# Slots of a tile taken in pairs from the ninth on

### What is the reference?

```python
h = relu(layernorm(x))
e = leaky_relu(h @ a[:F] + (h @ a[F:]).T, 0.2)
U = softmax(where(adj > 0, e, NEG_INF), axis=1)
prop_u = U @ h
rowsum = sum(U * 0.5 * U, axis=1)
feat = ...                 # from h, prop_u and rowsum, shrunk by 1e-6
pu = U @ feat
out = ...                  # from pu, feat, h0, rowsum
return x + out
```

### What was edited?

The weights in `SLOTW` for slots 9 to 16 become 2, 0, 2, 0, ..., so that a count above 8 is rounded up to an even one. From the ninth slot on there is one branch for two slots, in place of one for each slot and one for each group of four. GpSimd's gathers use the same helper as the other two engines, with the first four slots ahead of it.

```diff
+    KP2 = 8
...
+            late = SLOTW[:, KP2 + 1:KC - 1].rearrange("p (a b) -> p a b", b=2)
+            nc.gpsimd.memset(late[:, :, 0], 2.0)
+            nc.gpsimd.memset(late[:, :, 1], 0.0)
             nc.gpsimd.memset(SLOTW[:, KC - 1:KC], float(2 - KC))
...
+            def begin(k):
+                pool.indirect_dma_start(out=g[:, k, 0:w], out_offset=None, in_=table,
+                                        in_offset=bass.IndirectOffsetOnAxis(ap=ids[:, k:k + 1], axis=0),
+                                        **limit).then_inc(arrived, 16)
+
             def one(k):
                 with pool.If(slots > k + 1):
-                    pool.indirect_dma_start(out=g[:, k, 0:w], out_offset=None, in_=table,
-                                            in_offset=bass.IndirectOffsetOnAxis(ap=ids[:, k:k + 1], axis=0),
-                                            **limit).then_inc(arrived, 16)
-
-            def some(k):
-                for i in range(k, k + KG):
-                    one(i)
-                if k + KG < KR:
-                    with pool.If(slots > k + KG + 1):
-                        some(k + KG)
-            some(0)
+                    begin(k)
+
+            for k in range(KG):
+                one(k)
+            other_slots(pool, slots, begin)
...
         def other_slots(eng, slots, do):
 
-            def some(k):
+            def pairs(k):
                 with eng.If(slots > k + 1):
-                    for i in range(k, k + KG):
-                        if i == k:
-                            do(i)
-                        else:
-                            with eng.If(slots > i + 1):
-                                do(i)
-                    if k + KG < KR:
-                        some(k + KG)
-            some(KG)
+                    do(k)
+                    do(k + 1)
+                    if k + 2 < KR:
+                        pairs(k + 2)
+
+            with eng.If(slots > KG + 1):
+                do(KG)
+                for i in range(KG + 1, KP2):
+                    with eng.If(slots > i + 1):
+                        do(i)
+                pairs(KP2)
```

### What did one profiled run look like?

One profiled execution on the slowest core, in us unless ns is written; L12 is line 12 of the kernel. 1 busy time (PEld: TensorE's weight loads), 2 busy tenths in 40 slices (PEclk: granted clock), 3 DMA queues, 4 the chain that ended last, 5 costly groups with the idle time before them and its releaser, 6 DMA issues. The chain is left out here.

```text
span 1433.0 us, 27792 instructions
## 1 busy us (share of the span) xinstructions
PE 938.2 (65%) x3561; PEld 568.2 (40%) x3625; DVE 934.5 (65%) x5220; ACT 861.2 (60%) x1832; POOL 587.4 (41%) x644
## 2 busy tenths in 40 slices
PE   2545677777776766666777777677525655666766
PEld 2531244444444333333333333333314544544444
DVE  7765657777778878888888888887831222334454
ACT  4674567788888888888888888887321221211111
POOL 1004344443433323331222221221247777777775
PEclk9985688789889999999788787787556787888898
DMA  6989897889999999999999999993244566677886
GB/s 175 354 311 330 300 372 291 315 335 372 371 358 374 370 371 382 378 372 387 377 357 377 366 360 376 365 371 142 62 132 138 154 172 184 202 219 223 249 261 206
DMA packets 151678, 423.05 MB, mean 295 GB/s; under 512 B 30861, under 2 KB 113435, under 8 KB 135254
## 3 DMA queue, kind: packets, MB, share of 16 engines
q1 hardware_dynamic: 121484, 344.80, 65.1%
q0 software_dynamic: 30160, 77.90, 17.7%
HBM read 397.12 MB, written 33.90 MB: 301 GB/s over the span
## 5 line engine op out<-in xcount | busy, mean ns | idle before, releaser
L301 ACT ACTIVATE SG<-W,ABOVE 128x4096 bf16<-128x4096 f32 x126 | 467.0, 3706 | 68.3 <-DVE cnt L931 56.7
L613 POOL DMA_INDIRECT R<-haug_d,IDS x228 | 230.3, 1010 | 624.0 <-issue 624.0
L313 PE MATMUL TP<-SG,FOLD 128*128 128x512 bf16 x948 | 290.3, 441 | 4.7 <-issue 1.5
L655 ACT ACTIVATE DG<-ident,WSR 128x128 f32<-128x128 f32 x228 | 75.0, 391 | 305.4 <-PE ACC L669 285.7
L664 PE MATMUL ACC<-R,DG 128*128 128x256 f32 x538 | 191.2, 507 | 0.0
L1578 DVE SCALAR_TENSOR_TENSOR W<-ACC,SELF,W 128x256 f32<-128x256 f32 x63 | 30.5, 484 | 245.1 <-PE ACC L669 241.0
L663 PE MATMUL ACC<-XHO,ZB 128*128 128x256 bf16 x127 | 40.2, 316 | 208.3 <-ACTq L657 74.9
L313 PEld LDWEIGHTS TP<-SG,FOLD 128*128 128x128 bf16 x1008 | 113.2, 121 | 113.6 <-issue 52.6
L664 PEld LDWEIGHTS ACC<-R,DG 128*128 128x128 f32 x538 | 125.9, 250 | 22.1 <-issue 0.2
L613 POOL DMA_INDIRECT R<-feat_d,IDR x115 | 110.3, 959 | 35.1 <-issue 32.9
L613 POOL DMA_INDIRECT W<-feat_d,IDR x113 | 108.3, 959 | 34.4 <-issue 32.6
(11 more groups left out here) (282 smaller groups left out, 2249.8 us busy)
## 6 DMA issues: line engine op xcount, KB each, us to landing
W<-in_adj_dram SPq DMA_DIRECT2D x128, 2048.0 KB, 10.6
haug_d<-R POOLq DMA_DIRECT2D x8, 1056.0 KB, 9.8
HTS<-haug_d SPq DMA_DIRECT2D x64, 132.0 KB
R<-in_x_dram SPq DMA_DIRECT2D x8, 1024.0 KB, 6.6
feat_d<-FTS SPq DMA_DIRECT2D x64, 128.0 KB, 1.7
W<-in_x_dram SPq DMA_DIRECT2D x64, 128.0 KB
W<-in_L_gnn_h_dram SPq DMA_DIRECT2D x64, 128.0 KB
W<-feat_d SPq DMA_DIRECT2D x64, 128.0 KB
```

The source lines that it names most:

```text
L301: nc.scalar.activation(SG[:, u, half(h)], W2[:, u, half(h)], ACT.Sign, scale=2.0 ** 100, bias=ABOVE[:], accum_out=DEG[:, u, h:h + 1]).then ...
L313: nc.tensor.matmul(KP[u], FOLD[:, b], SG[:, u, b * FW:(b + 1) * FW], start=False, stop=False)
L613: pool.indirect_dma_start(out=g[:, k, 0:w], out_offset=None, in_=table, in_offset=bass.IndirectOffsetOnAxis(ap=ids[:, k:k + 1], axis=0), * ...
L655: nc.scalar.mul(DG[:, u, k], ident[:], weights[:, k:k + 1])
```

### How long did it take before?

| | before |
|---|---|
| median of 3 runs | 1428.6 us |
| time of the profiled execution | 1434.62 us |
| its span in the profile | 1433.0 us |
| PE busy | 938.2 us (65%) |
| DVE busy | 934.5 us (65%) |
| ACT busy | 861.2 us (60%) |
| POOL busy | 587.4 us (41%) |
| DMA mean | 295 GB/s |

### What was expected?

The prediction took GpSimd's gathers to bound the second pass. It summed 1428.6 + 2.5 (second pass) + 0.7 (first-pass gather) - 0.3 (branches) = 1431.5 us, range 1429.6 to 1433.3 us.

### Did it help?

New time over old: 1.0031, so close to no change.

| | before | after |
|---|---|---|
| median, 22 runs each | 1431.03 us | 1435.19 us |
| range of the runs | 1427.19 to 1437.23 us | 1429.80 to 1440.92 us |
| profiled execution | 1434.62 us | 1427.67 us |
| its span | 1433.0 us | 1426.1 us |
| gathers of slots, first and second pass | 228 and 228 | 230 and 230 |

The ratio is 1.0031, with a 95% interval of 1.0019 to 1.0043: 4.4 us slower (2.7 to 6.2). The profiled execution of the changed kernel is faster than all 22 runs in the table, and 7 us shorter than the profiled one before, so the two spans can't be set against each other; the parts of the trace that repeat can.

What follows compares the result with a forecast made beforehand.

Steps and rivals of the forecast that it cites:

- The second pass: GpSimd's gathers, one after the other with a period of 1.254 us: two more gathers on the path, 2.5 us more.
- The counts of slots: Read from gather starts: 15, 12, 10 and 9 slots for tiles 1 to 4, later tiles at most 8.
- The first pass: One extra gather may pass through, 0 to 1.3 us, taken as 0.7 us; saved branches give back 0.3 us.
- the extra diagonal on ScalarE: ScalarE, tiles 1 and 4: 0.39 us in each of the two tiles, half of it perhaps visible.
- VectorE's two long waits for a tail: Early tiles of the first pass: waits up to 8.5 us for a tail's landing, most likely for tiles 1 and 2.
- the slack that the prediction gave it: First pass, tile 4: slack, as VectorE's two waits were taken to be most likely for tiles 1 and 2.
- The saved branches: 12 fewer a pass on ScalarE and TensorE: about 1.5 us in the first pass, mostly off the path, counted as 0.3 us.
- the price of a branch: ScalarE: 28.8 us of issue gaps before 228 diagonals, 0.13 us each.
- The way to a faster kernel that the prediction named: First pass: branches and shorter code count on all engines, 3 to 5 us, giving about 1426.5 us; faster at 0.10.

### Why was the prediction right in direction and outside its range?

The main cause: rounding a count up above the eighth slot gives tiles 1 and 4, of 15 and 9 slots, one slot more each in both passes, and the branches that go gain nothing that shows. The rounding alone, with the old branches, took 1435.71 us against 1429.75 us (ratio 1.0033, 1.0018 to 1.0047); the whole change took 1435.19 us against 1431.03 us (1.0031, 1.0019 to 1.0043). TensorE's clock is no rival: its granted mean was 0.829 of full speed in the profiled execution before and 0.832 in the one after.

**The second pass: right.** The prediction read that GpSimd's gathers follow one another there from end to end, 0.95 us and a gap of 0.30 us, and put 2 x 1.25 = 2.5 us on the path. The row of gathers went from 368.29 to 370.75 us. That it met 2.5 us so closely is in part luck, because a second execution of the changed kernel had 368.98 us. Its first five tiles scatter less: 62.74 and 62.98 us in two executions without the extra slots, 65.02, 65.19 and 65.32 us in three with them, 2.3 us more. With 18 gathers more the row went to 391.81 us, 1.31 us each. With all 16 diagonals and products done in tiles 1 to 4 and the gathers left as they were it stayed at 368.30 us: in this pass only the gather counts.

**The counts of slots: right.** Times between tails in the timeline gave 15, 12, 10 and 9 slots for the first four sparse tiles; the profile after has 230 gathers a pass in place of 228.

**The first pass: the step that failed.** The prediction took 0.7 us for an extra gather and gave back 0.3 us for branches, 0.4 us in all. It named the extra diagonal on ScalarE and left it out of the sum, and it gave no price to the extra product on TensorE. The timed runs leave some 1.9 us for this pass: 4.4 us (2.7 to 6.2) less the 2.5 us of the second. By itself that interval, 0.2 to 3.7 us, doesn't rule out 0.4 us. An estimate from the means of all runs with and without the rounding, 46 against 63 in two sets, is 4.4 us (3.5 to 5.3), which leaves 1.0 to 2.8 us.

The traces show that the wrong half of the slot was priced. The prediction put VectorE's two long waits for a tail down to tiles 1 and 2. They are those of tiles 3 and 5, which got no extra slot; for tiles 1 and 4 VectorE did not wait for the tail, neither before nor after. So tile 4 has the slack that the prediction gave it, and tile 1 has it too. What did pass through is the diagonal with its product. In tile 4 the last product came 17.37 us after VectorE had taken the tail, in two executions without the extra slot, and 18.08, 18.13 and 18.08 us after it in three with it: 0.7 us. GpSimd starts the gathers of a tile only when the products two tiles before are done, 2.2 us after the last of them starts (207.84 to 210.02 us, 245.73 to 247.91 us), although VectorE wrote that tile's slot count over 5 us earlier (202.33 and 242.23 us). Its idle time ahead of tile 4, 3.23 us, is this wait, and that is how a later product delays the next gathers. By the first gather of tile 6 the two slots had cost 1.4 us.

Larger roundings give an average price. With 18 extra slots in the first four tiles the kernel took 37.7 us more, of which 23.5 us were in the second pass, so 14.2 us in the first: 0.8 us a slot (0.5 to 1.1). The halves run apart gave 0.37 us for the diagonal with its product and 0.5 us for the gather. At 0.8 us each the two slots would be 1.6 us, and 2.5 + 1.6 = 4.1 us is within the measured 4.4 us (2.7 to 6.2). But the average holds for two slots by luck at most: it contains gathers of tile 3, where VectorE does wait, and seven more of tile 4, more than its slack holds (with 16 gathers in tiles 1 to 4, VectorE waited 6.7 us for the tail of tile 4).

**The saved branches: worth nothing that shows.** Rounding with the old branches (1.0033) and rounding with the pairs (1.0031, and 1.0027 in a second set) are the same, and the new nesting without rounding was 1.0005 (0.9990 to 1.0020). GpSimd's gap stayed 0.30 us with fewer branches between gathers. On ScalarE the prediction divided the 28.8 us of issue gaps by 228 diagonals and took 0.13 us for the price of a branch. The timeline doesn't bear this out. The gaps stand once or twice in a tile, mostly 0.4 us before its first diagonal and 0.17 us before the fifth. Within a group the diagonals start every 0.29 us, whether a branch lies between them (6 in 1.86 us) or not (12 in 3.61 us, in a kernel without branches from the ninth slot on). So there was no idle time to win, and the gaps were 28.6 us after the change. The Trainium skill, Advanced Engine Details and Errata, Control Flow Timing, gives about 108 ns for a compare-and-branch. No run here shows that price: it is shorter than the 0.29 us from one diagonal to the next, and nothing of it shows between them. The way to a faster kernel that the prediction named, branches counting on all engines, did not come about.

**The range: missed for the most part by its base.** It was laid around 1428.6 us, the median of 3 runs that lay within 1.2 us of one another. Over 22 runs the kernel before has a median of 1431.03 us and a spread of 10 us. As a step over the kernel before, the prediction was 2.9 us (1.0 to 4.7) and 4.4 us was measured, inside it. As a time, 1435.19 us is outside 1429.6 to 1433.3 us; it is 3.7 us above the 1431.5 us predicted, 2.4 us of which are the base and 1.3 us the step.

**What stays open.** The 1.4 us that the two slots had cost at tile 6 can't be seen at tile 10 any more: from the first gather of tile 2 it is 167.56 to 167.66 us with them and 168.03 and 168.42 us without. Yet the timed runs put some 1.9 us on the first pass. How the loss gets to its end isn't shown; single executions scatter by 9 us behind tile 10, too much to look for it there.

### What carries over to other kernels?

Rounding a count up to save a branch trades a certain unit of work for a branch, so price the unit on every engine that repeats it, and look whether the branch was ever seen. A gap that is the same where several branches lie and where one lies hides them, and a sum of gaps divided by the instructions behind them is not the price of one branch: look in the timeline where the gaps stand. Whether a longer job has slack is read at the engine that takes its result, for the very tile that gets longer; count the rows off before a wait is put down to a tile. When a single run scatters by more than the effect, a larger dose (2 slots to 18) makes it visible, but its price for one unit holds only while the same wait ends last. And take the base from as many runs as the step needs.

### What did the runs show of the hardware?

- An indirect gather of 128 rows occupies GpSimd for 0.95 us (rows of 1,024 bytes, second pass) to 1.00 us (rows of 1,056 bytes, first pass). Where gathers follow one another the gap behind one is 0.30 us, whatever branches and loads lie between; the one exception seen was 0.7 us behind the first tail of the second pass, in two executions.
- ScalarE starts a 128 x 128 f32 diagonal every 0.29 us, though one takes 0.39 us, and a branch in front of each changes nothing (6 in 1.86 us with branches, 12 in 3.61 us with none from the ninth slot on).
- In the second pass, where GpSimd never pauses, some gathers take 1.02 us or more, 25 of 294 in one execution and 18 of 294 in another of the same kernel; the row is 1.8 us longer in the first, nearly all through that.
- The stretch of the first pass that streams `adj` (tile 10 to the start of the second pass) took 735.0, 725.7, 726.4, 732.5 and 733.8 us in five executions of the kernels with two extra slots or none, with no order between them. One profile of each kernel is no measure of a change of this size there.
